# First guess of the inverse root moved to GpSimd, two refinement steps instead of three, epsilon summed as a column

### What is the reference?

```python
def _layernorm(x, axis=-1, eps=1e-05):
    m = jnp.mean(x, axis=axis, keepdims=True)
    v = jnp.var(x, axis=axis, keepdims=True)
    return (x - m) / jnp.sqrt(v + eps)

# x: (64, 12, 224, 224) f32
pooled = x.reshape(Bb, Cc, n, K, n, K).sum(axis=(3, 5))        # 16 x 16 patches, n = 14
h = jnp.einsum('bcij,ce->bije', pooled, channel_weights)       # (64, 196, 192)
h = h + attention(_layernorm(h), W_qkv, b_qkv)                 # one head, softmax over 196 tokens
h = h + ffn(_layernorm(h), w_fc, b_fc, w_proj, b_proj, alpha_e, alpha_r)   # 192 -> 768, gelu, -> 192
```

### What does the change do?

The three scalar operations of `statistics` leave VectorE. Epsilon is written once, as one more column of the products that the norms sum. The first guess is made on GpSimd, directly from the sums; it is refined by one Newton step and one step of third order, 11 operations in all. The Gram masks carry a factor `VAR`, so that the constants of both steps come out right. The tile of the constant 1.5 is gone; the numbers of the steps at which VectorE reduces are moved down by one from the second on, with no other order.

```diff
@@ -83,7 +83,11 @@
 
 SLOTS = len(PIECES) * TILES
 LAG = 4
-MAGIC = float(0x5F3759DF)
+VAR = (3.0 / 256.0) ** (1.0 / 7.0)
+SECOND = 3.0 * VAR
+THIRD, THIRD_REST = 40.0 * VAR ** 3 / 3.0, 80.0 * VAR ** 6
+ROOT_OPS = 11
+MAGIC = float(0x5F3759DF + int(np.log2(VAR) * 2 ** 22) - 2 ** 31)
 
 
 
@@ -117,9 +121,8 @@
     },
 }
 DVE_ORDER = {
-    "statistics": 3,
     "loop": {
-        "reduce": (0, 4, 5, 6, 7, 8, 11, 12, 13, 14, 15, 17), "maxima": (81, 82), "context": 88, "norm1": 73,
+        "reduce": (0, 3, 4, 5, 6, 7, 10, 11, 12, 13, 14, 16), "maxima": (80, 81), "context": 87, "norm1": 73,
         "norm2": 146,
     },
 }
...
@@ -141,7 +144,7 @@
         for p in range(128):
             full[p, SEL_AT + COLS * (2 * t + half[p]) + PLANES * t + plane[p]] = 1.0
     block = np.kron(np.eye(GROUP), np.ones((Q, Q)))
-    full[:, MASK_G:MASK_G + 128] = block / EMBED
+    full[:, MASK_G:MASK_G + 128] = block * (VAR / EMBED)
     full[:, MASK_S:MASK_S + 128] = block / np.sqrt(EMBED)
     for b in range(GROUP):
         full[Q * b + ONE_P, ONE_B + Q * b + MAX_P] = 1.0
...
@@ -214,13 +217,12 @@
         u_four = sb("u_four", [HALF, 2, GROUP, 4, Q])
         uhat_tok = sb("uhat_tok", [HALF, 2, GROUP, BASIS])
         uhat_four = sb("uhat_four", [HALF, 2, GROUP, 4, Q])
-        prod = sb("prod", [HALF, 2, 2, GROUP, BASIS])
-        stat = sb("stat", [HALF, 4, 2, 2 * GROUP])
+        prod = sb("prod", [HALF, 2, 2, GROUP, BASIS + 1])
+        stat = sb("stat", [HALF, 2, 2, 2 * GROUP])
         newton = sb("newton", [HALF, 2, 2 * GROUP])
         phat_rows = sb("phat_rows", [128, TOKENS])
         b_rows = sb("b_rows", [128, TOKENS])
         probs_t = sb("probs_t", [HALF, GROUP, 2, TOKENS])
-        three_halves = sb("three_halves", [HALF, 2, 2 * GROUP])
         zero = sb("zero", [128, 1])
         row_inv = sb("row_inv", [HALF, 2, GROUP])
         warmed = sb("warmed", [128, 2 * GROUPS])
...
@@ -417,35 +418,30 @@
             def norm1(m):
 
                 if first(m):
-                    dve.wait_ge(setup_pool_self, 10)
+                    dve.wait_ge(setup_pool_self, 9)
+                    dve.memset(prod[:, 0, :, :, CHANNELS], VAR * EPS)
+                    dve.memset(prod[:, 1, :, :, BASIS], VAR * EPS)
                 dve.wait_ge(p_tok_ready, m + 1)
                 gram = ps[0:HALF, 0, 0:4 * COLS].rearrange("p (h g b r) -> p h g b r", h=2, g=2, b=GROUP)
                 dve.tensor_tensor(prod[:, 0, :, :, 0:CHANNELS], p_tok[:], gram[:, :, 1],
                                   ALU.mult).then_inc(norm1_multiplied, 1)
                 dve.wait_ge(norm1_multiplied, m + 1)
-                dve.tensor_reduce(stat[:, 0, 0, :], prod[:, 0, :, :, 0:CHANNELS].rearrange("p h b r -> p (h b) r"),
+                if not first(m):
+
+                    dve.wait_ge(root_steps, ROOT_OPS * m)
+                dve.tensor_reduce(stat[:, 0, 0, :], prod[:, 0, :, :, 0:CHANNELS + 1].rearrange("p h b r -> p (h b) r"),
                                   AX.X, ALU.add).then_inc(norm1_summed, 1)
 
             def norm2(m):
                 dve.wait_ge(g2_summed, m + 1)
                 gram2 = ps[0:HALF, 1, 0:256].rearrange("p (h b r) -> p h b r", h=2, b=GROUP)
-                dve.tensor_tensor(prod[:, 1], u_tok[:, :, :, 0:BASIS], gram2[:, :, :, 0:BASIS],
+                dve.tensor_tensor(prod[:, 1, :, :, 0:BASIS], u_tok[:, :, :, 0:BASIS], gram2[:, :, :, 0:BASIS],
                                   ALU.mult).then_inc(norm2_multiplied, 1)
                 dve.wait_ge(norm2_multiplied, m + 1)
+
+                dve.wait_ge(root_steps, ROOT_OPS * (m + 1))
                 dve.tensor_reduce(stat[:, 0, 1, :], prod[:, 1].rearrange("p h b r -> p (h b) r"),
                                   AX.X, ALU.add).then_inc(norm2_summed, 1)
-
-            def statistics(n, on):
-
-                if 1 in on:
-                    dve.wait_ge(norm1_summed, n)
-                if 2 in on:
-                    dve.wait_ge(norm2_summed, n - 1)
-                dve.tensor_scalar(stat[:, 1], stat[:, 0], EPS, None, ALU.add).then_inc(stat_steps, 1)
-                dve.wait_ge(stat_steps, 2 * n - 1)
-                dve.tensor_scalar(stat[:, 3], stat[:, 1], -0.5, None, ALU.mult)
-                dve.tensor_scalar(stat[:, 2].bitcast(I32), stat[:, 1].bitcast(I32), -0.5, MAGIC,
-                                  ALU.mult, ALU.add).then_inc(stat_steps, 1)
 
             def maxima(m, pair):
                 b = slice(2 * pair, 2 * pair + 2)
@@ -561,8 +557,6 @@
                             norm1(m)
                         if now == at["norm2"]:
                             norm2(m)
-                    if step == DVE_ORDER["statistics"] and (1 in on or 2 in on):
-                        statistics(n, on)
                     for piece, build_piece in SETUP.items():
                         if is_step(n, DVE_SETUP[piece][0]) and step == DVE_SETUP[piece][1]:
                             build_piece()
...
@@ -1093,22 +1086,39 @@
                 pool.wait_ge(setup_act, ACT_W1)
                 pool.tensor_tensor(w1_lo[:], w1_f32, w1_hi[:].bitcast(F32), ALU.subtract).then_inc(setup_pool, 1)
 
-            inv_std = stat[:, 2].rearrange("p k (h b) -> p k h b", h=2)
-
-            def inverse_roots(n):
-
-                at = 12 * (n - 1)
-                pool.wait_ge(stat_steps, 2 * n)
-                h, y = stat[:, 3], stat[:, 2]
-                for step in range(3):
-                    pool.tensor_tensor(newton[:], y, y, ALU.mult).then_inc(newton_steps, 1)
-                    pool.wait_ge(newton_steps, at + 4 * step + 1)
-                    pool.tensor_tensor(newton[:], newton[:], h, ALU.mult).then_inc(newton_steps, 1)
-                    pool.wait_ge(newton_steps, at + 4 * step + 2)
-                    pool.tensor_tensor(newton[:], newton[:], three_halves[:], ALU.add).then_inc(newton_steps, 1)
-                    pool.wait_ge(newton_steps, at + 4 * step + 3)
-                    pool.tensor_tensor(y, y, newton[:], ALU.mult).then_inc(newton_steps, 1)
-                    pool.wait_ge(newton_steps, at + 4 * step + 4)
+            inv_std = stat[:, 1].rearrange("p k (h b) -> p k h b", h=2)
+
+            def inverse_roots(n, on):
+
+                at = ROOT_OPS * (n - 1)
+                if 1 in on:
+                    pool.wait_ge(norm1_summed, n)
+                if 2 in on:
+                    pool.wait_ge(norm2_summed, n - 1)
+                var, y = stat[:, 0], stat[:, 1]
+                pool.tensor_scalar(y.bitcast(I32), var.bitcast(I32), -0.5, MAGIC,
+                                   ALU.mult, ALU.add).then_inc(root_steps, 1)
+                pool.wait_ge(root_steps, at + 1)
+                pool.tensor_tensor(newton[:], y, y, ALU.mult).then_inc(root_steps, 1)
+                pool.wait_ge(root_steps, at + 2)
+                pool.tensor_tensor(newton[:], newton[:], var, ALU.mult).then_inc(root_steps, 1)
+                pool.wait_ge(root_steps, at + 3)
+                pool.tensor_scalar(newton[:], newton[:], SECOND, None, ALU.subtract).then_inc(root_steps, 1)
+                pool.wait_ge(root_steps, at + 4)
+                pool.tensor_tensor(y, newton[:], y, ALU.mult).then_inc(root_steps, 1)
+                pool.wait_ge(root_steps, at + 5)
+                pool.tensor_tensor(newton[:], y, y, ALU.mult).then_inc(root_steps, 1)
+                pool.wait_ge(root_steps, at + 6)
+                pool.tensor_tensor(newton[:], newton[:], var, ALU.mult).then_inc(root_steps, 1)
+                pool.wait_ge(root_steps, at + 7)
+                pool.tensor_scalar(newton[:], newton[:], THIRD / 2.0, None, ALU.subtract).then_inc(root_steps, 1)
+                pool.wait_ge(root_steps, at + 8)
+                pool.tensor_tensor(newton[:], newton[:], newton[:], ALU.mult).then_inc(root_steps, 1)
+                pool.wait_ge(root_steps, at + 9)
+                pool.tensor_scalar(newton[:], newton[:], THIRD_REST - THIRD ** 2 / 4.0, None, ALU.add).then_inc(root_steps, 1)
+                pool.wait_ge(root_steps, at + 10)
+                pool.tensor_tensor(y, newton[:], y, ALU.mult).then_inc(root_steps, 1)
+                pool.wait_ge(root_steps, at + 11)
 
             def scale_p(m):
 
@@ -1186,7 +1196,7 @@
             def iteration(n, on):
                 for step in range(STEPS):
                     if step == POOL_ORDER["inverse_roots"] and (1 in on or 2 in on):
-                        inverse_roots(n)
+                        inverse_roots(n, on)
                     for k in sorted(on, reverse=True):
                         m, now = n - k, STEPS * k + step
                         at = order(POOL_ORDER, m)
```

More of the change, by code:

```diff
@@ L129 @@
 ACT_SETUP = {"coef": (0, 0), "basis": (0, 1), "w1": (1, 8), "w0t": (1, 8), "f": (1, 25)}
-DVE_SETUP = {"gram": (0, 0), "scores": (0, 8), "basis": (0, 8), "g2": (0, 14),
-             "biases": (0, 17), "resid": (1, 11), "f": (1, 18)}
+DVE_SETUP = {"gram": (0, 0), "scores": (0, 7), "basis": (0, 7), "g2": (0, 13),
```

(11 more changed lines are left out.)

### What did one profiled run look like?

The page is one execution under the profiler, slowest core; times in us unless marked ns, Lnnn a source line. Parts: engine busy times, 40 slices in busy tenths (PEclk is TensorE's granted clock), DMA queues, the critical chain, the costliest instruction groups (busy, mean ns, idle before and its releaser), DMA issues.

```text
span 499.4 us, 10230 instructions
## 1 busy us (share of the span) xinstructions
PE 426.2 (85%) x3794; PEld 369.5 (74%) x3794; DVE 415.4 (83%) x392; ACT 311.1 (62%) x765; POOL 338.3 (68%) x637
## 2 busy tenths in 40 slices
PE   3994792878989898989898989898989898998897
PEld 2743451567878787879797878787878787887797
DVE  2767779999999999999999999999999999823100
ACT  1012021658686777777777777786868686868572
POOL 2021614286868686868787877878787868687981
PEclk9999556599999999999999999999999999999899
DMA  7999999999999999999999999999999993000011
GB/s 244 349 388 405 407 406 405 405 401 394 391 384 405 404 407 396 405 394 408 401 407 391 406 401 406 396 407 406 406 398 406 399 406 122 29 22 29 21 50 50
DMA packets 54028, 166.74 MB, mean 334 GB/s; under 512 B 6031, under 2 KB 6812, under 8 KB 53978
## 3 DMA queue, kind: packets, MB, share of 16 engines
q1 hardware_dynamic: 53978, 166.08, 85.8%
HBM read 156.42 MB, written 9.63 MB: 333 GB/s over the span
## 4 chain that ended last, share of the span: by engine, by line
DVE 68%; PE 18%; issue 6%; ACT 3%; POOL 3%; DMA 1%; SPq 1%; DVEq 0%; POOLq 0%
DVE pooled L414 52%; PE ps L577 16%; DVE phat_tok L453 5%; DVE stat L444 5%; DVE stat L435 1%; DMA xs<-x 1%; DVE prod L432 1%; DVE stat L446 1%; DVE stat L426 1%; ACT probs_t L960 1%; DVE prod L423 1%; DVE stat L447 1%; POOL stat L1110 0%; POOL newton L1106 0%; POOL newton L1108 0%
## 5 line engine op out<-in xcount | busy, mean ns | idle before, releaser
L414 DVE TENSOR_REDUCE pooled<-xs 128x28 f32<-128x1792 f32 x192 | 329.9, 1776 | 9.2 <-DMA xs<-x 9.2
L1158 POOL TENSOR_TENSOR h_lo<-h_f,h_hi 128x448 fp32r<-128x448 f32 (+1 forms) x192 | 193.1, 1033 | 68.9 <-ACT h_hi L1010 68.8
L577 PE MATMUL ps<-w_hi,h_hi 128*112 128x192 f32 x672 | 183.0, 272 | 0.4 <-POOL h_lo L1158 0.4
L577 PE MATMUL ps<-w_hi,h_lo 128*112 128x192 f32 x672 | 176.0, 262 | 0.0
L577 PE MATMUL ps<-w_lo,h_hi 128*112 128x192 f32 x672 | 176.0, 262 | 0.0
L577 PEld LDWEIGHTS ps<-w_hi,h_hi 128*112 128x112 f32 x672 | 119.8, 178 | 8.7 <-issue 7.2
L1009 ACT ACTIVATE h_f<-ps 128x448 f32<-128x448 f32 (+1 forms) x192 | 98.0, 511 | 37.8 <-PE ps L577 35.7
L577 PEld LDWEIGHTS ps<-w_lo,h_hi 128*112 128x112 f32 x672 | 119.7, 178 | 1.7
L577 PEld LDWEIGHTS ps<-w_hi,h_lo 128*112 128x112 f32 x672 | 120.2, 179 | 0.0
L1010 ACT ACTIVATE h_hi<-ps 128x448 fp32r<-128x448 f32 (+1 forms) x192 | 98.1, 511 | 0.0
L577 PE MATMUL ps<-uhat_stack,f_stack 128*128 128x448 f32 (+1 forms) x192 | 76.6, 400 | 1.4 <-ACT h_hi L1010 1.4
(11 more groups left out here) (144 smaller groups left out, 607.5 us busy)
## 6 DMA issues: line engine op xcount, KB each, us to landing
xs<-x SPq DMA_DIRECT2D x336, 448.0 KB, 7.6
out<-out_sb SPq DMA_DIRECT2D x16, 336.0 KB, 8.5
out<-out_sb SPq DMA_DIRECT2D x16, 252.0 KB, 6.7
out_sb<-wfc SPq DMA_DIRECT2D x1, 576.0 KB
wproj_sb<-wproj SPq DMA_DIRECT2D x1, 576.0 KB
wqkv_sb<-wqkv SPq DMA_DIRECT2D x1, 432.0 KB
cf<-const_full SPq DMA_DIRECT2D x1, 400.5 KB, 3.3
h_f<-const_paired SPq DMA_DIRECT2D x1, 153.0 KB, 3.7
```

Of the source, the lines that this page charges most:

```text
L414: dve.tensor_reduce(pooled[n % 2][:, t, GRID * low:GRID * high].rearrange("p (i j) -> p i j", j=GRID), rows, AX.XY, ALU.add).then_inc(redu ...
L577: return pe.matmul(o, a, b, start=start, stop=stop)
L1158: pool.tensor_tensor(h_lo[:, t, columns[part]], h_f32[:, unit % 4, 0:width[part]], h_hi[:, t, columns[part]].bitcast(F32), ALU.subtract).t ...
```

### How long did it take before?

| | |
|---|---|
| time, median of 3 runs | 500.92 us (500.5 to 501.59) |
| profiled execution | 501.24 us, its span 499.4 us |
| granted clock, mean | 0.952 |
| busy share of the span | TensorE 85%, VectorE 83%, GpSimd 68%, ScalarE 62% |
| chain that ended last | VectorE 68%, TensorE 18%, issue 6%, ScalarE 3%, GpSimd 3%, DMA 1% |
| patch reductions (L414), 192 | 329.9 us busy, 9.2 us idle before them, waiting for x |
| adding epsilon (L444), 17 | 24.1 us busy, 1416 ns mean; shortest 174 ns, median 1568 ns, longest 2595 ns |
| Newton steps on GpSimd (L1104 to L1110) | 12 operations a group, each 0.22 us, starts 0.30 us apart |
| stretch 350 to 400 us | TensorE busy 45.1 of 50 us, VectorE 49.5, ScalarE 37.1, GpSimd 40.4; DMA 403 GB/s |
| highest DMA rate in a fortieth of the span | 407 GB/s |

### What did the forecast say?

VectorE was taken to set the pace; freeing it gives 23 us, of which the DMA's limit leaves 17 to 18, plus about 1 us in the tail: 482.5 us, range 477 to 491.

### Faster or slower?

New time over old: 0.961, so faster.

| | before | after |
|---|---|---|
| time, median | 501.25 us (500.5 to 501.99, 4 runs) | 481.67 us (481.55 to 481.84, 4 runs) |
| ratio, 95% interval | | 0.961 (0.9593 to 0.9626) |
| span of the profiled execution | 499.4 us | 479.9 us |
| VectorE busy, share of the span | 415.4 us, 83% | 386.1 us, 80% |
| VectorE idle before reductions of x, waiting for it | 9.2 us | 15.5 us |

The account below looks back on a forecast made before the run.

Parts of the forecast that it names:

- The main cause: VectorE's steady stream: three small statistics operations fill a 1.85 us stretch per group, the first taking 1.55 us, held up by GpSimd.
- VectorE could run at 23.7 us a group: VectorE's loop: removing the statistics stretch saves 1.8 us a group from about 25.5, 23 us over about 13 groups.
- The shorter root on GpSimd is needed: GpSimd's root: starts 0.4 us earlier, 11 operations instead of 12, 0.7 us in all; scores have 1.5 us slack against 1.85.
- The DMA cuts the gain: Loads of x: at 403 of some 407 GB/s, landing ends only about 3 us earlier, keeping 17 to 18 of 23 us.
- The end part gains about 1 us: Tail after VectorE's last reduction of x: depends on GpSimd and TensorE and gains about 1 us.
- The way it could have gone wrong: GpSimd's four scalar operations take 1 us and more each, root 3 to 4 us longer, 510 us; slower 0.04.

### Why was the prediction right?

The forecast was 482.5 us, in a range of 477 to 491; the measured time is 481.67 us.

**The main cause.** Before, VectorE set the pace, and in every group from about 100 us on it stood for about 1.4 us in one small operation, the tensor_scalar that adds epsilon: 1568 ns in the median, 174 ns where GpSimd stood still. It waited there until GpSimd's subtraction had ended. The operation in the profile of the kernel before, by line (ns min/median/max):

```profile
L444 DVE TENSOR_SCALAR stat<-stat x17: 174/1568/2595, 47.1 to 459.3; 98x16 f32<-98x16 f32 x17
```

The change leaves no scalar operation in VectorE's loop. One idle tensor_scalar of 98x16, put back into the changed kernel on tiles that nothing else uses, brought the time from 481.67 back to 502.95 us, at 1.95 us in the median for the operation; the same idle work as a reduction took 0.16 us and left the time at 481.07 us. So the hold-up is the cost that went from VectorE, about 1.4 of the 1.93 us a group that VectorE won (25.55 us against 23.62), and it hangs on the form of the operation, not on its place, its data or its semaphores. The Trainium skill, SBUF — State Buffer, Who interferes with whom, says the same: `tensor_scalar` can take the port pair that VectorE shares with GpSimd, and `tensor_reduce` on this chip cannot; both idle runs agree.

**VectorE could run at 23.7 us a group.** Forecast from 25.5 less 1.8. Measured 23.62 us a group up to 252 us, as forecast.

**The shorter root on GpSimd is needed.** The forecast had 1.5 us of slack ahead of the maxima, against 1.85 us by which VectorE comes earlier, and 0.7 us won on GpSimd. The step was right, and it weighs more than its one sentence says. With the three scalar operations moved to GpSimd but the three Newton steps kept, 15 operations in place of 11, the scores came 1.06 us late in every group, a group took 24.75 us, and the time was 493.83 us. So about 7.4 us of the gain come with the move alone, and the other 12.2 us only with the shorter arithmetic: 8.1 of them in the stream, the rest mostly at the end (68.4 us against 65.0), where that run also had TensorE at a lower granted clock (0.66 over 10 us, against 0.83 in the kernel after); the cause of this rest stays open. The term itself was a little smaller than forecast: 11 operations took 3.42 us against 3.60 for the 12 before, as a GpSimd tensor_scalar on floats takes 0.26 us and not 0.22; with the gap of 0.39 us that went ahead of it, that is 0.57 us, and the maxima start 0.14 us after the scores end.

**The DMA cuts the gain.** The forecast took 23 us off VectorE's work and let 17 to 18 us of it stand, since the loads could not run much above 403 GB/s. The traces show the mechanism: 15.6 us were won by the ninth group's maxima (268.10 before, 252.50 after), then VectorE began to wait for x and only 2.9 us more came in the next six groups; 18.5 us stood in all. With the loads halved (VectorE still reducing whole rows, partly of old data) the same kernel took 471.94 us, 23.62 us a group to the end, so the limit costs 9.7 us; the kernel before, with halved loads, stayed at 500.99 us.

The 17 to 18 us came out near the 18.5 measured partly by luck, as sizes inside this step were off and cancelled. With halved loads the change won 26.6 us in the stream (VectorE's last reduction of x ended at 432.8 us before and 406.2 after), not 23: a group gave 1.93 us and not 1.8, and an early execution of the held operation had cost 2.6 us. The DMA took about 8 us of this back, not 5 to 6. The loads ended near 409 us (340 GB/s in the 5 us from 405, at a rate of 408), not 412.5: from 100 to 150 us the rate was 407 GB/s against 393 before, and behind it 408 against 401 to 404. The 407 taken as the highest was no limit; the page of the kernel before has 408 in one fortieth, that of the kernel after 412. And VectorE did not come so close behind them: the last load was still 5.7 us ahead of its end at 414.9, where 3 was forecast.

**The end part gains about 1 us.** It went from 66.0 to 65.0 us, as forecast.

**The way it could have gone wrong.** The forecast named GpSimd's scalar operations at 1 us and more each, and then 510 us. They took 0.20 to 0.26 us.

### What carries over to other kernels?

Look at the spread of an operation, not only its mean: the same tensor_scalar at 174 ns here and 1568 ns there, with no semaphore wait ahead of it, is waiting for GpSimd inside its own busy time, and its end coincides with the end of a GpSimd instruction (here within 0.1 us). Take such an operation off the busy engine or give it another form (here the epsilon became a column of a reduction that had to run anyway), and then ask of each engine behind it how much slack it has before the pace setter needs it: here 1.5 us of slack were used up to 0.14, and with four more GpSimd operations the time was 12 us longer, of which 8 lay in the stream. When the pace setter gets faster, compute the next limit from the bytes a group and the highest rate seen; a full buffer of loads hid it here until about 270 us of a stream of 415 us.

### What did the runs show of the hardware that was not expected?

- VectorE's held operation mostly does not come in between two GpSimd instructions that follow each other closely. In the kernel before, one of 98x16 took 3.38 us at the end of the stream, across several GpSimd instructions of at most 1.2 us each, and ended when the last of them did. It is no rule without exception: the operation ahead of it (459.33) ended at 459.87, just as one pair of GpSimd's operations ended (459.84) and the next began (459.81). VectorE's timeline, then GpSimd's:

```profile
459.33 0.54 DVE L444 TENSOR_SCALAR stat<-stat 98x16 f32<-98x16 f32 x1
459.91 3.38 DVE L446 TENSOR_SCALAR stat<-stat 98x16 f32<-98x16 f32 x1
...
458.83 1.01 POOL L1148 TENSOR_TENSOR u_four<-u_tok,zero 98x200 fp32r<-98x200 f32 x2
459.81 1.21 POOL L1152 TENSOR_TENSOR u_four<-u_tok,u_four 98x200 f32<-98x200 f32 x2
460.96 2.29 POOL L1158 TENSOR_TENSOR h_lo<-h_f,h_hi 128x448 fp32r<-128x448 f32 x2
```

- An odd row length of 17 on both sides changed nothing in the hold-up (1569 ns against 1568).
- The integer tensor_scalar of the first guess was never seen held on VectorE (161 to 170 ns in 17 executions), but it always came right behind one that had waited; whether it can be held was not tried.
- In the stretch where VectorE waits for x, TensorE's granted clock reads 0.97 in the mean (300 to 400 us). It stands at 1.00 but for two drops to 0.50 (1.2 GHz), near 306 to 309 us and 381 to 384 us, each after TensorE had done little for 2 us (0.38 us busy from 302 to 304, 0.13 from 378 to 380). In the kernel before, and in the changed kernel with halved loads, every stretch of 50 us from 150 to 400 us reads 1.00. What the drops cost was not separated from the DMA's limit.
